# Row shifts and straddling values by DMA instead of TensorE and ScalarE, in a two-layer block on eight cores

### Which function is being tuned?

```python
def shift_token(t):
    t1, t2 = jnp.split(t, 2, axis=-1)
    t2 = jnp.pad(t2, ((0, 0), (1, 0), (0, 0)))[:, :-1]
    return jnp.concatenate([t1, t2], axis=-1)
...
def _layer(x, wqkv, qs, ksc, wo, lg, lb, w1, b1, w2, b2):
    h = shift_token(x)
    q, k, v = jnp.split(h @ wqkv, 3, axis=-1)       # 8 heads of 64
    ...                                              # l2norm, scale, rotary
    o = local_attention(q, k, v)                     # windows of 64, each sees itself and the one before
    x = x + o @ wo
    h = shift_token(x)
    h = (h - mu) / jnp.sqrt(var + 1e-05) * lg + lb
    a, g = jnp.split(h @ w1 + b1, 2, axis=-1)
    return x + (a * jax.nn.gelu(g, approximate=False)) @ w2 + b2
```

### What does the change do?

The residual stream lies in one tile of three blocks of 64 channels per row: the half to be shifted, the half that stays, and the shifted copy of the first. Blocks 0 and 1 are the residual, blocks 1 and 2 are the shifted input. So the channel halves of the residual are exchanged; the host exchanges them in `x`, in the weights that touch it, and in the output. A shift is three SBUF-to-SBUF transfers on the sync engine's queue, and there are four shifts for each sequence: after `mlstm_out`, after the first `mlp_down` and after the two `residual` steps. `v_mid` is filled by two transfers for each sequence and layer. The norm's result `nrm` has a tile of its own. All lists of steps and banks are new, and the sync engine has a list too.

```diff
+def moves(l, after_attention):
+    return 16 * 3 * (2 * (l - 1) + after_attention + 1)
...
-        x1 = per_seq("x1_", [P, NT, C])
-        xb = per_seq("xb", [P, NT, C])
+        stream = per_seq("stream", [P, NT, C + D])
+        nrm = per_seq("nrm", [P, NT, C])
...
+        straight = [t[:, :, 0:C] for t in stream]
+        shifted = [t[:, :, D:D + C] for t in stream]
...
                 def attention_values(b, l, t):
                     wait_evacuated(made[b, l, f"probs{t}"])
+                    if t == 1:
+                        pe.wait_ge(v_moved[b].sem, 16 * NT * l)
...
-                def shifted(b, l):
-                    use = claim((b, l, "shifted"))
-                    pe.wait_ge(x1_ready[b].sem, x1_ready[b].next())
-                    o = use.tile[:, 0:SEQ].rearrange("p (t c) -> p t c", t=NT)
-                    T.matmul(o[:, :, 0:D], ident[:, :], x1[b][:, :, 0:D], start=True, stop=True)
-                    T.matmul(o[:, :, D:C], down[:, :], x1[b][:, :, D:C], start=True, stop=True)
-                    last = T.matmul(o[0:1, 1, D:C], ident[:, P - 1:P], x1[b][:, 0, D:C], start=True, stop=True)
-                    full(use, to_dve, last)
...
-                    "layer_in": lambda b, l: turn_tile(b, l, xb[b], res_ready[b], "sT"),
+                    "layer_in": lambda b, l: turn_tile(b, l, shifted[b], rows_moved[b], moves(l, False), "sT"),
...
+                def shift_rows(b, l):
+                    sp.wait_ge(res_ready[b].sem, res_ready[b].next())
+                    for a, n in ((0, 112), (112, 15)):
+                        sp.dma_start(stream[b][a + 1:a + n + 1, :, C:C + D], stream[b][a:a + n, :, 0:D])\
+                          .then_inc(rows_moved[b].sem, 16)
+                    sp.dma_start(stream[b][0:1, 1, C:C + D], stream[b][P - 1:P, 0, 0:D]).then_inc(rows_moved[b].sem, 16)
...
+                def move_values(b, l, t):
+                    use = made[b, l, f"v{t}"][0]
+                    sp.wait_ge(use.free, use.value)
+                    a, o = t * WINDOW, (1 - t) * WINDOW
+                    sp.dma_start(v_mid[b][a:a + WINDOW, :, :], values[b][o:o + WINDOW, t, :, :]).then_inc(v_moved[b].sem, 16)
...
                 def shifted_T(b, l):
                     use = made[b, l, "sT"][0]
-                    tile = wait_full(use)
-                    A.activation(sT[b][0:D, :], tile[0:D, 0:SEQ], ACT.Copy)
-                    A.activation(sT[b][D:C, 1:SEQ], tile[D:C, 0:SEQ - 1], ACT.Copy).then_inc(use.free, 1)
+                    A.activation(sT[b][:, :], wait_full(use)[:, 0:SEQ], ACT.Copy).then_inc(use.free, 1)
...
                 def attention_v(b, l, t):
-                    A.activation(v[b][:, t, :, 0:D], src, ACT.Copy)
-                    A.activation(v_mid[b][t * WINDOW:(t + 1) * WINDOW, :, :], src[(1 - t) * WINDOW:(2 - t) * WINDOW, :, :],
-                                 ACT.Copy).then_inc(use.free, 1)
+                    A.activation(values[b][:, t, :, :], wait_full(use)[:, :].rearrange("p (h d) -> p h d", h=H), ACT.Copy)\
+                     .then_inc(use.free, 1)
...
                 def stats_of_shifted(b, l):
-                    wait_full(made[b, l, "shifted"][0])
-                    stats_of(b, shifted_rows(b, l))
+                    dve.wait_ge(rows_moved[b].sem, moves(l, True))
+                    stats_of(b, shifted[b])
```

More of the change, by code:

```diff
@@ L30 @@
 LAYERS = (1, 2)
-TENSOR, SCALAR, VECTOR, GPSIMD = range(4)
+TENSOR, SCALAR, VECTOR, GPSIMD, SYNC = range(5)
 GATES, LNG, LNB, LG, LB, B1, BI, BF = 0, 40, 44, 48, 50, 52, 64, 65
@@ L40 @@
     "setup": {
[L41 to L46, removed]
+        "picks": (None, None, None, (  0,), None),
+        "masks": (None, None, None, (  2,), None),
+        "scale_weights": (None, (  2,), None, (  4,), None),
+        "scale_tables": (None, None, None, (  5,), None),
@@ L47 @@
+        "split_biases": (None, None, (  2,), None, None),
+        "fold_biases": ((  6,), None, ( 10,), None, None),
     },
     MLSTM: {
[L49 to L57, removed]
[9 rows of a table removed]
-        "outputs_norm": (None, None, ( 37,  25,  70,  58), None),
-        "outputs0": (( 54,  48,  94,  86), ( 29,  26,  55,  46), None, None),
-        "outputs1": (( 55,  49,  95,  87), ( 30,  27,  57,  47), None, None),
@@ L70 @@
-        "mlstm_project": (( 57,  51,  99,  92), None, ( 44,  38,  82,  74), ( 20,  18,  37,  32)),
-        "mlstm_residual": (None, None, ( 49,  40,  88,  76), ( 23,  19,  40,  34)),
-        "mlstm_out": (None, None, ( 52,  42,  91,  78), None),
-    },
-    1: {
-        "layer_in": (( 72,  58, 114, 100), ( 39,  31,  76,  62), None, None),
[18 rows of a table removed]
[L94 to L97, removed]
[3 rows of a table removed]
-        "mlp_down": ((153, 131, 199, 178), None, (128, 106, 167, 152), None),
-    },
@@ L103 @@
-    2: {
-        "layer_in": ((155, 133, 201, 180), (115,  95, 159, 141), None, None),
[18 rows of a table removed]
[L123 to L126, removed]
[3 rows of a table removed]
-        "mlp_down": ((241, 250, 251, 252), None, (204, 217, 219, 221), None),
-        "final_stats": (None, None, (206, 218, 220, 222), ( 84,  85,  86,  87)),
-        "final": (None, None, (208, 223, 225, 224), None),
+        "x_stats": (None, None, (  0,   3,   9,   8), (  1,   3,   6,   8), None),
@@ new lines @@
+        "x_norm": (None, None, (  1,   6,  11,  16), None, None),
+        "x_turn": ((  0,   8,  30,  37), (  0,   4,  15,  18), None, None, None),
+        "gates": ((  1,  10,  38,  39), (  1,   7,  30,  23), (  4,  12,  39,  36), None, None),
+        "heads_q": ((  3,  16,  72,  40), (  6,  10,  42,  19), None, None, None),
+        "gate_bias": ((  4,  12,  51,  46), None, (  5,  13,  40,  38), None, None),
+        "heads_k": ((  2,  11,  59,  41), None, (  7,  14,  47,  34), None, None),
@@ new lines @@
+        "heads_v": (( 27,  20,  78,  57), ( 14,  13,  46,  32), None, None, None),
+        "heads_o": ((  9,  17,  79,  44), (  8,  12,  47,  22), None, None, None),
[9 rows of a table added]
+        "outputs_norm": (None, None, ( 32,  25,  75,  66), None, None),
+        "outputs0": (( 42,  32,  97,  86), ( 20,  16,  59,  48), None, None, None),
+        "outputs1": (( 43,  33,  98,  87), ( 21,  17,  60,  49), None, None, None),
+        "mlstm_project": (( 45,  36, 100,  89), None, ( 37,  31,  82,  71), ( 16,  14,  36,  32), None),
@@ new lines @@
+        "mlstm_residual": (None, None, ( 41,  33,  85,  73), ( 18,  15,  38,  35), None),
+        "mlstm_out": (None, None, ( 43,  35,  87,  76), None, (  1,   0,   8,   6)),
+    },
+    1: {
+        "layer_in": (( 58,  50, 112, 101), ( 33,  24,  76,  63), None, None, None),
[18 rows of a table added]
+        "residual": ((125, 111, 172, 154), None, (102,  92, 148, 129), None, ( 12,  10,  20,  18)),
+        "shifted": (None, None, (105,  95, 151, 133), ( 47,  45,  64,  58), None),
+        "shifted_norm": (None, None, (109, 101, 153, 137), None, None),
+        "mlp_in": ((132, 127, 182, 164), ( 95,  88, 142, 126), None, None, None),
[3 rows of a table added]
+        "mlp_down": ((143, 133, 189, 171), None, (121, 112, 160, 147), None, ( 15,  14,  25,  19)),
+    },
@@ new lines @@
+    2: {
+        "layer_in": ((153, 138, 194, 176), (115,  98, 153, 136), None, None, None),
[18 rows of a table added]
+        "residual": ((213, 200, 229, 221), None, (184, 172, 202, 195), None, ( 28,  26,  31,  30)),
+        "shifted": (None, None, (190, 176, 206, 198), ( 79,  80,  83,  82), None),
+        "shifted_norm": (None, None, (192, 193, 209, 200), None, None),
+        "mlp_in": ((220, 225, 238, 232), (184, 191, 200, 195), None, None, None),
[3 rows of a table added]
+        "mlp_down": ((235, 237, 244, 243), None, (208, 212, 222, 220), None, None),
+        "final_stats": (None, None, (210, 214, 223, 221), ( 84,  85,  87,  86), None),
+        "final": (None, None, (213, 219, 225, 224), None, ( 33,  32,  35,  34)),
@@ L133 @@
     },
 }
-STORED = (1, 0, 3, 2)
 BANKS = (
-    "0123456701243756017543601273546073461203754206154302615704326537210421603574162074162035741036257140",
-    "3624076243015376756012546013413470167034210423564273514356120763450723156041567243124536047530162546",
-    "2736215326134052706342507142506731427527031603724153726415370261542730645130645207415721540361547032",
-    "61023654710654720634720643207512350176",
+    "0123456701623176012304537162054362741305762413057613246053271465071504761250036012356506510640762352",
@@ L143 @@
+    "1367356731540361470365147036514653146750346275027513274056327514605271430267150674527134752140363216",
+    "4031765716574213074216350635602367150423647214275041603751620514620130257015720145615763642304263045",
+    "734052763504125374061253470612",
 )
@@ L224, in block_kernel @@
         ident_bf = sb("ident_bf", [P, P], BF16)
-        down = sb("down", [P, P])
         first_band = sb("first_band", [P, P], BF16)
@@ L276, in block_kernel @@
```

(118 more changed lines are left out.)

### What did one profiled run look like?

One profiled execution on the slowest core, in us unless ns is written; L12 is line 12 of the kernel. 1 busy time (PEld: TensorE's weight loads), 2 busy tenths in 40 slices (PEclk: granted clock), 3 DMA queues, 4 the chain that ended last, 5 costly groups with the idle time before them and its releaser, 6 DMA issues.

```text
span 317.5 us, 6918 instructions; the slowest of 8 cores (314.0 to 317.5 us)
## 1 busy us (share of the span) xinstructions
PE 265.2 (84%) x2525; PEld 193.5 (61%) x2528; DVE 238.1 (75%) x561; ACT 201.5 (63%) x548; POOL 198.2 (62%) x242
## 2 busy tenths in 40 slices
PE   0898999898987978599797889896999888679991
PEld 0565565597553636477566558765766667568891
DVE  2697188889889989899678787479538886853586
ACT  1366624783351428998289898965997886964340
POOL 7474111134398159777999899769837999933112
PEclk9997899999997989999799999997999999979997
DMA  6960000000000000000000000000000000000002
GB/s 141 328 220 2 1 2 0 2 1 2 2 0 0 3 0 3 2 0 2 1 2 0 3 1 2 2 1 2 0 3 0 2 0 2 3 1 2 2 0 66
DMA packets 3507, 6.41 MB, mean 20 GB/s; under 512 B 401, under 2 KB 2449, under 8 KB 3346
## 3 DMA queue, kind: packets, MB, share of 16 engines
q1 hardware_dynamic: 3186, 5.42, 5.7%
q10 hardware_dynamic: 288, 0.56, 0.5%
HBM read 5.45 MB, written 0.52 MB: 19 GB/s over the span
## 4 chain that ended last, share of the span: by engine, by line
DVE 45%; PE 19%; POOL 14%; ACT 10%; issue 8%; DMA 3%; DVEq 1%; SPq 0%; POOLq 0%
DVE prod L1176 8%; POOL rs L811 4%; ACT work L949 4%; POOL rotr L804 4%; DVE stats L1025 3%; DVE ss L1179 3%; DVE smax L1197 3%; DMA x_in<-x 3%; PE bank L612 2%; DVE qT L1148 2%; DVE qT L1144 2%; DVE work L1125 2%; PE bank L613 2%; PE bank L624 2%; DVE xb L1038 2%
## 5 line engine op out<-in xcount | busy, mean ns | idle before, releaser
L949 ACT ACTIVATE work<-bank,nbias,rs 128x128 f32<-128x128 f32 x128 | 57.0, 470 | 5.7 <-DVE nbias L1199 5.6
L804 POOL TENSOR_TENSOR rotr<-prod 128x256 f32<-128x256 f32 x64 | 45.6, 735 | 20.5 <-DVEq L1184 18.9
L811 POOL TENSOR_TENSOR rs<-ss,minus_half 128x8 f32<-128x8 f32 x32 | 53.9, 1685 | 2.9 <-POOL rotr L804 2.0
L537 PE MATMUL bank<-wqkv_sb,sT 128*128 128x512 f32 x96 | 49.5, 640 | 4.1 <-ACT sT L914 2.1
L1176 DVE TENSOR_TENSOR prod<-bank,rot 128x1024 f32<-128x1024 f32 x32 | 39.1, 1221 | 11.7 <-ACT sqr L929 4.8
L780 POOL TENSOR_SCALAR veps<-mv 128x2 f32<-128x2 f32 x28 | 6.5, 234 | 45.5 <-DVEq L1032 45.1
L537 PEld LDWEIGHTS bank<-wqkv_sb,sT 128*128 128x128 f32 x96 | 17.6, 203 | 19.8 <-issue 12.9
L929 ACT ACTIVATE sqr<-bank 128x512 f32<-128x512 f32 x32 | 18.9, 605 | 16.1 <-PE bank L537 16.0
L949 ACT ACTIVATION_READ_ACCUMULATOR work<-bank,nbias,rs 128x1 f32 x128 | 27.7, 217 | 0.0
L789 POOL TENSOR_SCALAR_AFFINE_SELECT work<-work 128x512 f32<-128x512 f32 x16 | 10.6, 684 | 27.4 <-ACTq L903 27.4
L1197 DVE TENSOR_REDUCE smax<-bank 128x4 f32<-128x512 f32 x32 | 21.8, 683 | 2.7 <-PE bank L568 2.0
(11 more groups left out here) (151 smaller groups left out, 703.9 us busy)
## 6 DMA issues: line engine op xcount, KB each, us to landing
wqkv_sb<-wqkv_in SPq DMA_DIRECT2D x1, 1536.0 KB, 13.3
work<-w_in SPq DMA_DIRECT2D x1, 682.0 KB, 8.4
x_in<-x SPq DMA_DIRECT2D x4, 128.0 KB, 8.2
mw<-mlstm_w_in ACTq DMA_DIRECT2D x1, 512.0 KB, 8.1
mw<-mlstm_w_in SPq DMA_DIRECT2D x1, 512.0 KB, 7.9
wo_sb<-wo_in SPq DMA_DIRECT2D x1, 512.0 KB, 13.8
out<-x SPq DMA_DIRECT2D x4, 128.0 KB, 1.9
work<-rotary_in SPq DMA_DIRECT2D x1, 384.0 KB, 10.3
```

The lines of the kernel that those rows point to most:

```text
L537: T.matmul(use.tile[:, :], sT[b][:, t * P:(t + 1) * P], wqkv_sb[:, l - 1, w * HD:(w + 1) * HD], start=True, stop=True))
L804: g.tensor_tensor(r[:, w, :, a:a + 32], prod[w][:, 0, :, a:a + 32], prod[w][:, 1, :, o:o + 32], ALU.add).then_inc(g_step.sem, 1)
L811: return g.tensor_tensor(rs[b][:, t, w, :], ss[b][:, t, w, :], minus_half[:, 0:H], ALU.pow)
L949: ins = A.activation(probs[b][t][:, h, :], use.tile[:, j * P:(j + 1) * P], ACT.Exp, scale=rs[b][:, t, 0, h:h + 1], bias=nbias[b][:, t, h:h ...
```

### How long did it take before?

| what | us |
|---|---|
| time, median of 3 runs | 319.51 |
| the profiled execution's own time | 319.19 |
| its span, slowest core | 317.5 |
| TensorE busy | 265.2 (84%) |
| VectorE busy | 238.1 (75%) |
| ScalarE busy | 201.5 (63%) |
| GpSimd busy | 198.2 (62%) |

### Did it help?

The kernel now needs 3.4% less time.

The changed kernel takes 308.72 us (median of 4 runs, 307.66 to 316.8) against 319.44 us of the kernel before; the ratio is 0.9655, with a 95% interval of 0.9629 to 0.9681, and by the medians it is 10.7 us faster.

A forecast was written before the change was run, and what follows sets the result against it. The prediction took the kernel as bound partly by TensorE's work and partly by the order of the chain. TensorE -6, ScalarE about -1 and tail latency +2 us gave -5 us, 314.5 us, range 306.5 to 321.

The forecast's parts named there:

- TensorE's saved work: TensorE's shift products after the attention, 9.1 us, removed; 60 to 70% of it was to show in the time, -6 us.
- the latency of the shifts in the tail: Row shifts by transfer at about 2 us each, exposed at the kernel's end, about 1 us at each of two: +2 us.
- the new order: The new lists of steps over the whole kernel: called unreadable from rows, given no term, only a wider range.
- ScalarE's saving: ScalarE's second copy of the values and one layer-input copy removed: about 1 us of 12.5 us, being seldom waited for.
- other sequences cover the shifts in the body: Before the tail, steps of the other sequences can cover the latency of the row shifts; no cost was added there.
- The rival: VectorE's chain sets the pace, TensorE's saving becomes idle time, last sequence's four shifts exposed: +4.5 us, 324 us; chance of slower 0.22.

### Why was the prediction wrong?

The forecast was 314.5 us, a gain of 5 us of which TensorE's saved work should bring 6, ScalarE's 1, and the latency of the shifts in the tail take 2. The kernel gained 10.7 us. The direction was right and the time lay in the range given (306.5 to 321 us), but the gain is more than twice the one forecast, and it does not come from where the sum had it.

**The step that failed is the one without a term: the new order.** The prediction said that how good the new order is can't be read from rows, let it widen the range, and put it at zero. It is the main cause. With the new order and banks kept but every transfer of rows and values undone, so that TensorE and ScalarE did all the old work again, the kernel took 311.54 us against 319.53 us: 8.0 of the 10.7 us. TensorE was busy as long as before (264.4 against 265.2 us); its idle time fell by 9 us. GpSimd's share of the chain that ended last fell from 14% to 8%. Which of the moved steps does this is not shown: only the lists as a whole were exchanged, and with them went the new banks, the stream in one tile, the norm's own tile and eight bank uses fewer, whose parts no run separates.

**TensorE's saved work was counted at 60 to 70%, and pays about a quarter.** With the three products of the shift added again, their results unused, the changed kernel took 310.94 us: 2.2 us (uncertain by 1.6, so at most 45%) for 8.5 us of products. The step from busy share to time was wrong: TensorE is busy 85% of the span, but most of what it is spared becomes idle time. The kernel without transfers beside the changed one points the same way, though there ScalarE's work and the latency of the shifts change too: TensorE works 5.7 us less in the latter, the span is 2.0 us shorter, and its idle time is 3.7 us longer.

**ScalarE's saving was sized about right.** With the second copy of the values back on ScalarE the changed kernel took 310.25 us, 1.2 us more by the ratios (not resolved by the intervals); in the old order the same copy moved by DMA gave 2.0 us (317.57 against 319.53). The forecast had 1 us for all of ScalarE's 12.5 us; the copy of the values is 9.5 of them.

**The latency was sized wrongly in two ways that cancel.** The forecast took a shift for 2 us, from one store that lands after 1.9 us. A shift is three transfers, and the sync engine issues them one behind the other: from VectorE's write to the first reader it was 3.5 to 4.0 us for most of the shifts that were waited for, and 4.8 us for two. On the other side, the 2 us that it should cost in the tail did not come: the tail from the last attention residual on got shorter, 20.6 us against 22.1, and in the same order without transfers it took 21.3. During the last shift of 4.0 us VectorE had steps of other sequences and waits for ScalarE, and waited for the transfer itself 0.62 us. The forecast that other sequences cover the shifts in the body held, in the new order: in the whole changed kernel TensorE and VectorE wait 4.6 us for 16 shifts.

**The rival, that TensorE's saving becomes idle time and the latency of the shifts makes the kernel slower, came true in the old order alone.** The transfers with the old lists took 348.8 us, 29 us more than the kernel before: TensorE waited 31.1 us for shifted rows and VectorE 14.9 us. The values alone by DMA in the old order took 317.57 us, so the rows do the harm (the rows alone by DMA were not run there). The prediction priced this rival at 4.5 us because it counted only one sequence's shifts, in the tail; in a fixed list each wait for a shift stalls whatever stands behind it, of all sequences, and there were eight such waits on TensorE and six on VectorE.

Put together: the order alone 8.0 us; the transfers, in that order, another 2.8 us (by the ratios 0.0104 of 319.5 us, 3.3 us, uncertain by about 1.1); the transfers without it minus 29 us. The order is worth something by itself, and without it the transfers are worth less than nothing. One thing stays open: with all the work added but the row transfers kept, the kernel took 314.16 us, 2.6 us more than with no transfers at all (by the ratios 2.4 us, uncertain by 2.0). Its waits for shifts, 3.1 us in the trace, are of that size, but no run separates them.

### What carries over to other kernels?

When a diff moves work and replaces the fixed lists of steps as well, price the lists as a term of their own: look at the idle time of the busiest engine (52 us here), since a better order can recover a part of it with no work removed (9 us here). Look at all the waits of an engine before calling one of them won: in the kernel with the new order and no transfers GpSimd's wait ahead of the rotation fell from 20.5 to 7.5 us, and another of its waits grew from 45.5 to 70.9. A move from an engine to DMA is not priced by the engine's busy share (a quarter of TensorE's 8.5 us showed in the time); count the whole latency, issue of every transfer included, and ask for each reader what its engine has to do in the meantime. If its list has the reader next, every transfer is a stall.

### What did the hardware show beside this?

The size of these short transfers hardly mattered: in the median 0.2 KB landed 1.7 us after issue, 56 KB after 2.0, 128 KB after 2.3. The Trainium skill, "DMA: Bandwidth & Descriptors", section "Anatomy of one DMA — SWDGE (gpsimd) path", gives a fixed cost of about 2 us that is mostly the receipt of the last write, for transfers issued by GpSimd; the landings of this kernel, issued by the sync engine between tiles of SBUF, agree with its size; what the time is made of no run here shows. Issuing had a cost of its own: the two transfers of 56 and 7.5 KB of a shift kept the sync queue 1.6 to 2.0 us together, and the smallest 0.6 us. So in a shift about as much time passed before the last of its three transfers was issued (1.6 to 2.0 us) as that one took to land (1.7 us).

TensorE also ran slower where it waited. In the old order with transfers it was busy 270.8 us, against 258.7 us in the changed kernel with the same products. The mean of its projections from the layer's input was 708 ns, and 640 ns in the kernel before (first line):

```profile
L537 PE MATMUL bank<-wqkv_sb,sT 128*128 128x512 f32 x96 | 49.5, 640 | 4.1 <-ACT sT L914 2.1
...
L546 PE MATMUL bank<-wqkv_sb,sT 128*128 128x512 f32 x96 | 55.1, 708 | 2.1 <-DVEq L1162 1.8 <-ACT qT L957 0.3
```

The median of these products is 592 ns in both kernels and the longest 1221 and 1223 ns, so it is the share of slow ones that grew. The mean granted clock of the cores was 0.909 to 0.925 of full speed, against 0.956 to 0.973 before. In these traces the granted clock has two levels, full speed (2.4 GHz) and half of it (1.2 GHz), and a value between is a mean of time at both. On the slowest core it fell to the lower level 14 times, against 7 times in the kernel before. Seven of the 14 falls lie within or at the end of one of TensorE's eight waits for a shift, and one comes 1.7 us behind the other wait. One such wait of 5.1 us ended at 103.9 us, for instance, and from 103.2 to 109.9 us the granted clock was 0.50. The Trainium skill, "TensorE: Matmul & The Clock Gate", section "Part 1: The HAM clock gate", states that the throttled clock is the default and activity releases it; the trace agrees in so far as the lower level set in with these waits. So part of the 29 us is not waiting but slower work behind the waits; how much, no run separates.
